# Sums of probability blocks by GpSimd ahead of the denominator product in a causal attention stage

**Profiler page.** One profiled execution on the slowest core, in us unless ns is written; L12 is line 12 of the kernel. 1 busy time (PEld: TensorE's weight loads), 2 busy tenths in 40 slices (PEclk: granted clock), 3 DMA queues, 4 the chain that ended last, 5 costly groups with the idle time before them and its releaser, 6 DMA issues.

```text
span 2427.7 us, 48126 instructions
## 1 busy us (share of the span) xinstructions
PE 2304.6 (95%) x20347; PEld 1275.3 (53%) x20437; DVE 1348.5 (56%) x2069; ACT 856.9 (35%) x1380; POOL 641.8 (26%) x472
## 2 busy tenths in 40 slices
PE   6899959999999996989899999999999999999998
PEld 4445537777777773545344444444444544444443
DVE  6544366676776650777866666666666678100000
ACT  3211106777777773243333333333333222100000
POOL 2523311222222222243243243233233200100000
PEclk9999969999999998999999999999999999999999
DMA  4322132112112102223323323323322476714110
GB/s 173 130 91 63 52 79 89 43 40 54 45 38 55 46 21 63 87 82 104 84 56 84 79 60 80 79 62 77 79 66 61 113 193 148 245 35 128 35 35 35
DMA packets 118390, 193.58 MB, mean 80 GB/s; under 512 B 16352, under 2 KB 83680, under 8 KB 115264
## 3 DMA queue, kind: packets, MB, share of 16 engines
q1 hardware_dynamic: 118176, 190.50, 27.6%
HBM read 139.86 MB, written 50.07 MB: 78 GB/s over the span
## 4 chain that ended last, share of the span: by engine, by line
PE 46%; DVE 2%; SPq 2%; DMA 1%; issue 1%; ACT 0%; DVEq 0%; ACTq 0%
PE d_ps L1176 32%; PE d_ps L1202 14%; SPq L1070 1%; DVE wos L1526 1%; DVE region L1537 1%; DMA d_zn<-in_down_sz 1%; DMA held<-h_rows 0%; SPq L1054 0%; DVE wos L1516 0%; DVE wos L1514 0%; DVE wos L1531 0%; DVE d_o_st L1544 0%; SPq L1047 0%; DVE region L1708 0%; ACT region L1352 0%
## 5 line engine op out<-in xcount | busy, mean ns | idle before, releaser
L811 DVE TENSOR_REDUCE b_mpart<-b_m 128x4 f32<-128x512 f32 x576 | 357.3, 684 | 176.9 <-PE b_m L701 176.8
L1176 PE MATMUL d_ps<-region,d_wc 128*128 128x512 f16 (+1 forms) x1848 | 402.6, 380 | 8.0 <-ACT wos L1303 5.4
L1176 PE MATMUL d_ps<-region,held 128*128 128x512 f16 (+1 forms) x1848 | 400.7, 379 | 0.0
L757 ACT ACTIVATE region<-b_st,k_score 128x512 f32<-128x512 f32 x576 | 349.2, 696 | 89.9 <-PE b_st L688 89.1
L1176 PEld LDWEIGHTS d_ps<-region,d_wc 128*128 128x128 f16 (+1 forms) x1848 | 185.2, 100 | 223.1 <-issue 11.3
L1176 PEld LDWEIGHTS d_ps<-region,held 128*128 128x128 f16 (+1 forms) x1848 | 185.0, 100 | 213.8
L701 PE MATMUL b_m<-b_kst,b_qst 96*128 96x128 f16 x2304 | 230.4, 225 | 30.9 <-DMA b_kst<-k_rows 20.8
L719 PE MATMUL b_av<-region,held 128*32 128x128 f32 x4608 | 233.7, 275 | 0.0
L719 PE MATMUL b_av<-region,b_ones 128*32 128x128 f32 x4608 | 231.4, 273 | 0.0
L688 PE MATMUL b_st<-b_qst,b_kst 98*128 98x512 f16 x576 | 219.7, 386 | 5.6 <-ACT region L757 5.4
L701 PEld LDWEIGHTS b_m<-b_kst,b_qst 96*128 96x128 f16 x2304 | 174.1, 100 | 86.2 <-DVE b_mpart L811 17.9
(11 more groups left out here) (195 smaller groups left out, 2734.5 us busy)
## 6 DMA issues: line engine op xcount, KB each, us to landing
b_qst<-q_rows SPq DMA_DIRECT2D x48, 256.0 KB, 4.2
wos<-in_gu_sz SPq DMA_DIRECT2D x40, 256.0 KB, 6.7
h_rows<-d_xin SPq DMA_DIRECT2D x40, 256.0 KB, 2.6
h_rows<-d_x SPq DMA_DIRECT2D x40, 256.0 KB, 3.0
d_zn<-in_gu_sz SPq DMA_DIRECT2D x36, 256.0 KB, 6.8
a_xin<-in_x SPq DMA_DIRECT2D x16, 512.0 KB, 5.6
q_rows<-a_rhl SPq DMA_DIRECT2D x64, 128.0 KB
region<-den_rows SPq DMA_DIRECT2D x64, 128.0 KB, 2.7
```

What stands on the lines that cost most here:

```text
L757: nc.scalar.activation(p32[:, G % RING, :], ST[G % ST_RING][:], ACT.Exp, scale=K.k_score[:, u // 4:u // 4 + 1]).then_inc(exp_done, 1)
L811: nc.vector.tensor_reduce(mpart[:, :, l, s - base(l)], M[G % M_RING][:].rearrange("p (h c) -> p h c", h=GQ), AX.X, ALU.max).then_inc(m_red, 1)
L1176: last = nc.tensor.matmul(bank(e, j)[0:w, :], wc[c % 2][:, j, a, k, 0:w], K.X[:, 4 * b:4 * b + 4, FACTOR[j], x, k, :], start=(j in OPENS a ...
```

**Starting point.**

- time, median of 3: 2428.81 us (2427.7 to 2430.13)
- the profiled execution, time / span: 2429.82 us / 2427.7 us
- TensorE, VectorE, ScalarE, GpSimd busy, of the span: 95%, 56%, 35%, 26%
- matmuls with ones (L719): 4608, busy 231.4 us
- matmuls with values (L719): 4608, busy 233.7 us
- exponentials (L757): 576, 696 ns each
- row maxima (L811): 576, 684 ns each
- masks on GpSimd (L858): 128, 634 ns each
- attention stage: from about 370 to about 925 us, TensorE's granted clock 1.00 of full speed from 400 to 900 us

**Reference program.**

```python
scores = einsum('bhgtd,bhkd->bhgtk', qg, k) / sqrt(DH)
scores = where(causal, scores, finfo(float32).min)
attn = softmax(scores, axis=-1)
ctx = einsum('bhgtk,bhkd->bhgtd', attn, v)
```

**Modification.** Six pairs of neighbouring blocks in each unit, (11, 12), (13, 14), (16, 17), (22, 23), (24, 25) and (26, 27), are added by GpSimd, each pair into one of four new buffers of 128 x 512 float32. The twelve blocks of these pairs are multiplied with the values as before, but no longer with ones; the sum of each pair is multiplied with ones once, by four matmuls. GpSimd adds a pair whose second block lies in batch k in its iteration k + 1, behind that iteration's masks and ahead of the normalising. TensorE takes the sums of batch k in iteration k + 2, just ahead of weighing batch k + 1. ScalarE, before it overwrites a place of the ring, also waits for the sum that reads the place.

```diff
 NQ = BB // QB
 NQUADS = UNITS * NQ
 MAX_LEAD = NQ + 2
-RING, ST_RING, M_RING = 2 * QB, 3, 3
+RING, ST_RING, M_RING, SUM_RING = 2 * QB, 3, 3, 4
+
+UNIT_PAIRS = ((11, 12), (13, 14), (16, 17), (22, 23), (24, 25), (26, 27))
 
 
 def base(l):
@@ -566,6 +568,23 @@
     if not 0 <= g < NQUADS:
         return []
     return [(g * QB + i, g // NQ, g % NQ * QB + i) for i in range(QB)]
+
+
+def pairs_in(g):
+
+    n = len(UNIT_PAIRS)
+    return [(u * n + i, u, a, b) for _, u, s in blocks_of(g) for i, (a, b) in enumerate(UNIT_PAIRS) if b == s]
+
+
+def pairs_begun(G):
+
+    u, s = divmod(G, BB)
+    return u * len(UNIT_PAIRS) + sum(a <= s for a, _ in UNIT_PAIRS)
+
+
+def alone(s):
+
+    return all(s not in p for p in UNIT_PAIRS)
 
 
 def unit_maxed(g):
@@ -592,6 +611,7 @@
         cu = K.work[:, RING * QW:RING * QW + 2 * T].rearrange("p (b n) -> p b n", b=2)
         den = K.work[:, RING * QW + 2 * T:RING * QW + 3 * T]
         rden = K.work[:, RING * QW + 3 * T:RING * QW + 4 * T]
+        psum = [K.work[:, RING * QW + 4 * T + i * QW:RING * QW + 4 * T + (i + 1) * QW] for i in range(SUM_RING)]
         ST = [ps(f"st{i}", [P, QW], F32) for i in range(ST_RING)]
         M = [ps(f"m{i}", [P, QW], F32) for i in range(M_RING)]
         AV = [ps(f"av{i}", [P, 2, 2, P], F32) for i in range(2)]
@@ -601,6 +621,7 @@
         rows_t, rows_out, rows_in = sem("rows_t"), sem("rows_out"), sem("rows_in")
         st_done, exp_done, mask_done, av_done = (sem(n) for n in ("st_done", "exp_done", "mask_done", "av_done"))
         cu_ok, den_ok = sem("cu_ok"), sem("den_ok")
+        sum_ok, den_done = sem("sum_ok"), sem("den_done")
         d_flat, d_inv, d_dram, d_in = sem("d_flat"), sem("d_inv"), sem("d_dram"), sem("d_in")
         norm_ok, c_hi, c_lo = sem("norm_ok"), sem("c_hi"), sem("c_lo")
         wo_hi, wo_lo = sem("wo_hi"), sem("wo_lo")
@@ -714,13 +735,23 @@
                     wait(pe, den_ok, bank - 1)
                 kt = u % 2 * UT + key_tile(s)
                 v = K.vals[:, kt, u // 2 * DH:(u // 2 + 1) * DH]
-                for x, lhs in ((0, v), (1, ones[:])):
+                for x, lhs in ((0, v), (1, ones[:]))[0:2 if alone(s) else 1]:
                     for h in range(GQ):
                         last = nc.tensor.matmul(AV[bank % 2][h * DH:(h + 1) * DH, x, l % 2, :], lhs,
                                                 p32[:, G % RING, h * P:(h + 1) * P],
                                                 start=(first and x == 0), stop=(final and x == 1),
                                                 skip_group_check=True)
                 last.then_inc(av_done, 1)
+
+            def weigh_pair(n, u, a, b):
+                l = tile_of(b)
+                bank = u * 4 + l // 2
+                pe.wait_ge(sum_ok, n + 1)
+                for h in range(GQ):
+                    last = nc.tensor.matmul(AV[bank % 2][h * DH:(h + 1) * DH, 1, l % 2, :], ones[:],
+                                            psum[n % SUM_RING][:, h * P:(h + 1) * P],
+                                            start=False, stop=False, skip_group_check=True)
+                last.then_inc(den_done, 1)
 
             def rows(u, G):
 
@@ -737,6 +768,8 @@
                         scores(*st[i])
                     if m:
                         scores_for_max(*m[i])
+                for b in pairs_in(g - 2):
+                    weigh_pair(*b)
                 for b in av:
                     weigh(*b)
                 if maxed is not None:
@@ -754,6 +787,8 @@
             def exps(G, u, s):
                 act.wait_ge(st_done, G + 1)
                 wait(act, av_done, G - RING + 1)
+                if G >= RING:
+                    wait(act, sum_ok, pairs_begun(G - RING))
                 nc.scalar.activation(p32[:, G % RING, :], ST[G % ST_RING][:], ACT.Exp,
                                      scale=K.k_score[:, u // 4:u // 4 + 1]).then_inc(exp_done, 1)
 
@@ -767,6 +802,7 @@
 
                 bank = u * 4 + a
                 act.wait_ge(av_done, u * BB + base(2 * a + 2))
+                wait(act, den_done, u * len(UNIT_PAIRS) + sum(b < base(2 * a + 2) for _, b in UNIT_PAIRS))
                 wait(act, norm_ok, u - 1)
                 nc.scalar.activation(cu[:, u % 2, a * 2 * P:(a + 1) * 2 * P],
                                      AV[bank % 2][:, 0, :, :].rearrange("p t n -> p (t n)"), ACT.Copy).then_inc(cu_ok, 1)
@@ -858,6 +894,13 @@
                 nc.gpsimd.affine_select(out=d, in_=d, compare_op=ALU.is_ge, fill=0.0, base=0,
                                         pattern=[[0, GQ], [1, P]], channel_multiplier=-1).then_inc(mask_done, 1)
 
+            def add(n, u, a, b):
+                G = u * BB + b
+                pool.wait_ge(exp_done, G + 1)
+                wait(pool, den_done, n - SUM_RING + 1)
+                nc.gpsimd.tensor_tensor(psum[n % SUM_RING], p32[:, (G + a - b) % RING, :], p32[:, G % RING, :], ALU.add)\
+                    .then_inc(sum_ok, 1)
+
             def normalise(u):
                 pool.wait_ge(d_in, (u + 1) * 64)
                 pool.wait_ge(cu_ok, (u + 1) * 4)
@@ -872,6 +915,8 @@
                 for G, u, s in blocks_of(g):
                     if s == base(tile_of(s)):
                         mask(G, u, s)
+                for pair in pairs_in(g - 1):
+                    add(*pair)
                 u, q = divmod(g - 3, NQ)
                 if q == 0 and 0 < u <= UNITS:
                     normalise(u - 1)
```

**Forecast.** TensorE was taken to bound the attention, busy 97.4 of 100 us. Waits of 2.8 us a unit against 1.3 saved lose 1.5 us, times 16 is 24 us: about 2454 us, range 2440 to 2474.

**Outcome.** The edit cost 1.0% of the run time.

| | time, us | ratio to the kernel before, 95% interval |
|---|---|---|
| before, runs beside it | 2429.47 | |
| changed kernel | 2454.90 (2451.28 to 2458.39) | 1.0103 [1.0083, 1.0123] |

A forecast was written before the change was run, and what follows sets the result against it.

The forecast's parts named there:

- the sum: The prediction's reckoning for the attention: 2.8 us of waits a unit against 1.3 saved, 1.5 lost, times 16 is 24 us.
- The main cause: Three additions of batch 2 stand behind block 21's mask on GpSimd; only one fits in the 1.2 us before TensorE's weighing.
- The addition's length: One 128x512 addition on GpSimd: estimated 1.2 us, from 2.37 us for a 128x1024 multiplication; 1.53 us as the slower case.
- The saving: On TensorE each pair drops one 0.22 us set of four matmuls, six a unit: 1.3 us a unit, 21 us over 16.
- The waits: TensorE waits 2.0 us behind block 21's mask and 0.5 us behind block 28's; with hand-overs 2.8 us a unit.
- ScalarE's wait: ScalarE's new waits for the ring were claimed to fall into the same delay as TensorE's, with no size of their own.
- the balance of a unit: Per attention unit, 2.8 us of waits against 1.3 us saved: 1.5 us lost.
- The 0.3 us for hand-overs: An estimate of some 0.3 us a unit for hand-overs, included in the 2.8 us of waits.
- The rival that additions cost time wherever they stand: Set up for the experiments, no chance given: 96 GpSimd additions slow other engines; 2440 to 2455 us even ahead of masks.

**Why the prediction was right.**

The prediction was 2454 us and the time is 2454.9 us. The mechanism was right; that the number is met to 1 us is luck, since the sum took nearly twice the loss of an ordinary unit and had no term for the clock.

**The main cause was foreseen: the additions come too late by their place in GpSimd's order.** Three of them (3.7 us) stand behind the mask of block 21, which in the kernel before ends only about 1.2 us before TensorE begins the next weighing. With the additions put ahead of the masks, and nothing else changed, the kernel took 2423.9 us, 31 us less than the changed kernel's 2454.9 us and 0.34% [0.22, 0.47] less than before.

**The addition's length was right.** It was put at 1.2 us, half of a 128x1024 multiplication; three in a row took 3.71 us. Only beside a long VectorE operation did one take 2.27 us.

**The saving was right as TensorE's own time.** 1.3 us a unit, 21 us in all, was counted for 96 sets of matmuls. With one block of each pair left out of the denominators, and no addition made, the kernel took 2413.5 us for 2430.6 us, 17 us less: a unit gained 1.1 us, and TensorE gave 0.2 us back at the transpose of the maxima, where it waits for VectorE. In the changed kernel that wait does not show.

**The waits were right in place and in size.** The sum had TensorE 2.0 us a unit late behind the mask of block 21 and 0.5 us behind that of block 28. In the changed kernel's trace it is 1.25 us late because ScalarE must not overwrite the ring before the first addition, 0.67 us for the third sum, together 1.9 us, and 0.57 us behind the mask of block 28. That ScalarE's wait falls into the same delay was said; that it would be the longer part was not.

**The step that failed is the balance of a unit: 1.5 us lost was predicted, 0.8 us was measured** (36.78 us for 35.98 us in the undisturbed units). The 0.3 us for hand-overs does not show. And the sum overlooked that TensorE was already 0.4 us late in each unit at the transpose of the maxima; in the new delay this wait is hidden. So 2.5 us of delay, less 0.4 us and less 1.3 us saved, leaves 0.8 us. Over 16 units that is 13 us and not 24 us.

**The rest of the loss was not in the prediction: TensorE's clock.** Right after the waits that the sums cause, the changed kernel shows stretches of 3.4 us with the granted clock at 1.2 GHz in place of 2.4 GHz; the two units with one in the middle of the stage took 38.46 us, 1.7 us more than the rest. The profiled execution has four of them in the attention, some 7 us. With the 13 us of the balance that makes 20 of the 21 us by which the attention is longer there. That execution is the fastest of four and has the highest mean clock, 0.977; the others have 0.974 and 0.975 and took up to 7 us longer, but where their clock fell is not on record. When TensorE's waits were filled with products of zeros, the stretches were gone from the attention and the kernel took 2443.0 us, 12 us less, with sums just as late. Only 4 us of that is seen in the attention, by one trace of each kernel; that the clock cost 12 us is therefore not shown. The same waits stand in all units, and why the clock fell behind some of them only stays open. The Trainium skill, "TensorE: Matmul & The Clock Gate", Part 1, says that a gate sets the clock by how busy the engine has been of late; the filled waits agree.

**The rival that additions cost time wherever they stand holds in part.** Between the saving alone (2413.5 us) and the additions ahead of the masks (2423.9 us) lie 10 us. Beside GpSimd's additions VectorE's operations with two inputs in SBUF take about 1210 ns for 193 ns and 2140 ns for 1274 ns. TensorE then waits 15.2 us at the transpose of the maxima from 400 to 900 us, where it waited 7.2 us with the saving alone, and the eight units with the longer of these operations take 0.5 us more than the others. The Trainium skill, "GPSIMD Engine Reference", section 1, says that GpSimd shares its SBUF interfaces with VectorE and names such operations; the trace agrees, and the reductions out of PSUM, 684 and 683 ns, are untouched. The prediction had no term for this, and in the changed kernel most of it is hidden behind the waits for the sums: an ordinary unit's 0.8 us is accounted for without it.

In sum, by medians: 17 us saved, 10 us for the additions themselves, 31 us for their being late. Of the 31 us, 12 us went when the waits were filled.

**What to carry to other kernels.**

Work given to an engine with time to spare is as late as what stands before it in that engine's order: compare the end of its last forerunner (here a mask) with the moment at which the bound engine asks, and put work whose inputs are long ready ahead of work that must wait. Look for every consumer of the new work, also the engine that may not overwrite its inputs. Short waits of a bound matmul engine can cost more than their length (here 1.7 us more in a unit in which the clock fell), so look at the granted clock behind them.

**What the runs showed of the hardware.**

- TensorE's granted clock fell to half for 3.4 us behind waits of 1.1 and 0.5 us that lay within 2 us, in two of the units in the middle of the stage and not in the others with the same waits; at the end of the stage it fell twice more, where the first wait was 1.8 us. With the waits filled by products of zeros it did not fall in the attention.
- A VectorE operation on only 128x32 elements took 1207 ns while GpSimd made the additions, and 193 ns without them; a longer one (1274 ns alone) and the addition beside it slowed each other, to 2124 ns and 2268 ns.
